# The inverse root mean squares of batches 1 to 3, refined on GpSimd between its table sums

## The edit

For batches 1 to 3 GpSimd adds the epsilon, makes the first guess and does three Newton steps, 14 dependent instructions, behind the 17th, 63rd and 108th sum of its table work. VectorE's and ScalarE's scaling wait for GpSimd's semaphore. VectorE keeps the refinement of batch 0, and its eight remaining token steps move to slots 10 and 11, the first of them to the front of slot 10.

```diff
+RMS_AFTER = (17, 63, 108)
...
+        POOL_STEPS = 14
+
+        def pool_rsqrt(b):
+
+            e, v, r, t = nc.gpsimd, rms_v[:, :], rms_r[:, :], rms_t[:, :]
+            c0 = POOL_STEPS * (b - 1)
+            e.wait_ge(sq, (b + 1) * 2 * TB)
+            e.tensor_scalar(v, ms[:, :], RMS_EPS, None, ALU.add).then_inc(rms_pool, 1)
+            e.wait_ge(rms_pool, c0 + 1)
+            e.tensor_scalar(r.bitcast(I32), v.bitcast(I32), -0.5, float(0x5F3759DF), ALU.mult, ALU.add)\
+                .then_inc(rms_pool, 1)
+            for k in range(2, POOL_STEPS, 4):
+                e.wait_ge(rms_pool, c0 + k)
+                e.tensor_tensor(t, r, r, ALU.mult).then_inc(rms_pool, 1)
+                e.wait_ge(rms_pool, c0 + k + 1)
+                e.tensor_tensor(t, t, v, ALU.mult).then_inc(rms_pool, 1)
+                e.wait_ge(rms_pool, c0 + k + 2)
+                e.tensor_scalar(t, t, -0.5, 1.5, ALU.mult, ALU.add).then_inc(rms_pool, 1)
+                e.wait_ge(rms_pool, c0 + k + 3)
+                e.tensor_tensor(r, r, t, ALU.mult).then_inc(rms_pool, 1)
+
+        def wait_rms(e, b):
+            if b:
+                e.wait_ge(rms_pool, POOL_STEPS * b)
+            else:
+                e.wait_ge(rms_ref, RSQRT + 2)
...
                             pool.wait_ge(lut_sum, n_sum)
+                            if n_sum in RMS_AFTER:
+                                pool_rsqrt(1 + RMS_AFTER.index(n_sum))
...
             def query_scale(b, k):
 
-                act.wait_ge(rms_ref, (RSQRT + 1) * (b + 1) + 1)
+                wait_rms(act, b)
...
                 elif n < 2 * TB:
                     t = n - TB
-                    dve.wait_ge(rms_ref, c0 + RSQRT)
+                    wait_rms(dve, b)
...
-                    if 8 <= u <= 11 and k in TOKEN_AT:
-                        j = len(TOKEN_AT) * (u - 8) + TOKEN_AT.index(k)
-                        token_step(j if j <= RSQRT else j + TB, m)
+                    if 10 <= u <= 11 and k in TOKEN_AT:
+                        j = len(TOKEN_AT) * (u - 10) + TOKEN_AT.index(k)
+                        if j < TB + 4:
+                            token_step(1 + RSQRT + TB + j, m)
```

More of the change, by code:

```diff
@@ L254, in build @@
         at_root = sem("at_root")
+        rms_pool = sem("rms_pool")
         wo_b_in = sem("wo_b_in")
@@ L1152, in token_step @@
                 kr = cd[:, :, QR + KR:DOWN]
-                c0 = (RSQRT + 1) * b + 2
                 n = k - 1 - RSQRT
                 if k == 0:
-                    dve.wait_ge(sq, (b + 1) * 2 * TB)
+                    dve.wait_ge(sq, 2 * TB)
                     nc.vector.tensor_scalar(rms_v[:, :], ms[:, :], RMS_EPS, None, ALU.add).then_inc(rms_ref, 1)
                 elif n < 0:
-                    cols = slice(AT_COLS if b else TB, AT_COLS + 2 * TB)
-                    rsqrt_step(k - 1, rms_ref, c0, both_v[:, cols], both_r[:, cols], both_t[:, cols])
+                    cols = slice(TB, AT_COLS + 2 * TB)
+                    rsqrt_step(k - 1, rms_ref, 2, both_v[:, cols], both_r[:, cols], both_t[:, cols])
                 elif n < TB:
-                    dve.wait_ge(rms_ref, c0 + RSQRT)
+                    wait_rms(dve, b)
                     nc.vector.tensor_scalar(cd[:, n, 0:QR], cd[:, n, 0:QR], rms_r[:, 2 * n:2 * n + 1], None, ALU.mult)\
```

## The computation

```python
def _rms_norm(x, w):
    return x * jax.lax.rsqrt(jnp.mean(x * x, axis=-1, keepdims=True) + EPS) * w
...
q_c = _rms_norm(x @ wq_down.T, q_norm_w)        # 192 columns
q_nope = (q_c @ wq_up.T).reshape(bs, seq_len, NH, D_NOPE)
kv_c = _rms_norm(x @ wkv_down.T, kv_norm_w)     # 64 columns
...
def _ghost_linear(x, idx, lut):
    w = lut[idx]
    return jnp.einsum('bsh,oh->bso', x, w)
```

## The kernel as it stood

| what | value |
|---|---|
| median of 3 runs | 791.73 us (790.97 to 792.04) |
| profiled execution, its own time | 788.41 us |
| its span | 786.6 us |
| TensorE matmul busy | 744.6 us (95%) |
| VectorE busy | 661.4 us (84%) |
| ScalarE busy | 586.2 us (75%) |
| GpSimd busy | 466.6 us (59%) |
| chain that ended last, by engine | PE 54%, issue 14%, ACT 13%, DVE 13% |

### Profiler output for the unedited kernel

One profiled execution on the slowest core, in us unless ns is written; L12 is line 12 of the kernel. 1 busy time (PEld: TensorE's weight loads), 2 busy tenths in 40 slices (PEclk: granted clock), 3 DMA queues, 4 the chain that ended last, 5 costly groups with the idle time before them and its releaser, 6 DMA issues.

```text
span 786.6 us, 15155 instructions
## 1 busy us (share of the span) xinstructions
PE 744.6 (95%) x4556; PEld 643.5 (82%) x4556; DVE 661.4 (84%) x2168; ACT 586.2 (75%) x1451; POOL 466.6 (59%) x392
## 2 busy tenths in 40 slices
PE   4789999999999999999999899999999999999998
PEld 4678888878888887878888788877888898898887
DVE  4878999998899998899998999996867888878643
ACT  3368999987999887999987799996537566684222
POOL 0569999999999999999999999990000000000000
PEclk9899999999999999999999999999999999999999
DMA  9832000001010000111000210000000000000000
GB/s 226 260 86 42 22 19 17 15 15 21 22 22 15 21 15 14 22 22 21 15 15 22 62 22 21 15 14 21 0 1 2 0 1 1 2 14 15 28 28 28
DMA packets 20656, 23.97 MB, mean 30 GB/s; under 512 B 6848, under 2 KB 15488, under 8 KB 20192
## 3 DMA queue, kind: packets, MB, share of 16 engines
q1 hardware_dynamic: 19072, 20.85, 10.6%
q0 software_dynamic: 624, 2.12, 0.8%
q10 hardware_dynamic: 880, 0.04, 0.1%
HBM read 11.46 MB, written 2.10 MB: 17 GB/s over the span
## 4 chain that ended last, share of the span: by engine, by line
PE 54%; issue 14%; ACT 13%; DVE 13%; DVEq 0%; ACTq 0%
PE bank L672 11%; PE bank L674 11%; PE bank L673 11%; ACT prob L910 6%; PE bank L1638 5%; ACT prob L890 2%; ACT pt_hi L919 2%; DVE pt_lo L1251 2%; DVE o_b L1257 2%; DVE bias_m L1200 2%; PE bank L1655 2%; PE bank L1666 1%; PE bank L1652 1%; PE bank L637 1%; PE bank L1668 1%
## 5 line engine op out<-in xcount | busy, mean ns | idle before, releaser
L823 POOL TENSOR_SCALAR hot<-raw_gu,lut 128x352 f32<-128x352 int32 x120 | 178.4, 1486 | 12.2
L829 POOL TENSOR_TENSOR total<-total,hot 128x352 f32<-128x352 f32 (+1 forms) x168 | 159.2, 947 | 14.0
L890 ACT ACTIVATE prob<-bank,bias_m 128x128 f32<-128x128 f32 (+3 forms) x256 | 135.9, 531 | 32.4 <-DVE bias_m L1200 31.9
L1200 DVE CUSTOM_DVE_ANT_0 bank<-bank,mask 128x128 f32<-128x128 f32 (+3 forms) x256 | 125.6, 494 | 19.0 <-issue 17.0
L910 ACT ACTIVATE prob<-prob,rden 128x128 f32<-128x128 f32 (+3 forms) x240 | 122.3, 554 | 6.9 <-DVE rden L1234 5.7
L1251 DVE TENSOR_TENSOR pt_lo<-bank,pt_hi 128x512 fp32r<-128x512 f32 x160 | 109.2, 682 | 12.8 <-ACT pt_hi L919 12.3
L1638 PE MATMUL bank<-ident,prob 128*128 128x128 f32 x640 | 98.9, 277 | 13.2 <-ACT prob L910 10.7
L919 ACT CAST pt_hi<-bank 128x512 fp32r<-128x512 f32 x160 | 94.5, 590 | 11.7 <-PE bank L1638 7.9
L1638 PEld LDWEIGHTS bank<-ident,prob 128*128 128x128 f32 x640 | 72.8, 140 | 31.1 <-ACT prob L910 23.7
L823 POOL TENSOR_SCALAR hot<-raw_dn,lut 128x352 f32<-128x352 int32 (+1 forms) x60 | 87.0, 1450 | 6.1
L672 PE MATMUL bank<-kt_hi,qt_hi 128*128 128x128 f32 (+3 forms) x256 | 86.7, 339 | 1.1 <-ACT prob L890 0.6
(11 more groups left out here) (213 smaller groups left out, 2033.2 us busy)
## 6 DMA issues: line engine op xcount, KB each, us to landing
o_b<-o_a SPq DMA_DIRECT2D x64, 128.0 KB, 2.2
x<-in_L_attn_a_x_dram SPq DMA_DIRECT2D x4, 512.0 KB, 8.2
wo_nat<-in_L_attn_a_wo_dram SPq DMA_DIRECT2D x1, 2048.0 KB, 13.8
out_dram<-x SPq DMA_DIRECT2D x16, 128.0 KB, 1.8
wqu<-in_L_attn_a_wq_up_dram SPq DMA_DIRECT2D x2, 768.0 KB, 8.3
wo_b<-wo_a SPq DMA_DIRECT2D x2, 512.0 KB, 4.4
wqr<-in_L_attn_a_wq_rope_dram SPq DMA_DIRECT2D x4, 192.0 KB, 7.1
raw_dn<-in_L_ffn_down_idx_dram POOLq DMA_DIRECT2D x1, 688.0 KB, 7.5
```

The lines of the kernel that those rows point to most:

```text
L823: nc.gpsimd.tensor_scalar((hot if v else total)[:, 0:n], raw[:, c:c + n], float(v), lut[:, v:v + 1], ALU.is_equal, ALU.mult).then_inc(lut_ ...
L829: nc.gpsimd.tensor_tensor(dst, total[:, 0:n], hot[:, 0:n], ALU.add).then_inc(lut_sum, 1)
L890: nc.scalar.activation(prob[:, n % 2, h, 0:w], bank[2 + h % 2][:, 0:w], ACT.Exp, bias=bias_m[:, n % 2, h:h + 1], scale=-1.0, accum_out=den ...
L1200: nc.vector.tensor_tensor_reduce(out=bank[2 + h % 2][:, 0:w], in0=bank[2 + h % 2][:, 0:w], in1=mask[:, TB * P - w:TB * P], scale=1.0, scal ...
```

## Measured

The edit hardly moved the run time (+0.34%).

The changed kernel took 794.62 us (median of 14 runs, 792.81 to 797.85) against 792.34 us for the kernel before (14 runs, 789.82 to 795.37): a ratio of 1.0034, 95% interval 1.0019 to 1.0049, or about 2.7 us slower. The forecast was 794.5 us.

What follows compares the result with a forecast made beforehand. VectorE's nearly full queue was taken to bound attention; its saving of most of 8 us is lost waiting for batch 3's roots, 3.7 us late, less some slack: net 2.8 us slower, 794.5 us, range 789.0 to 799.0.

Steps and rivals of the forecast that it cites:

- The cause: At batch 3's scaling: GpSimd's roots come late, the wait blocks VectorE's and ScalarE's queues and loses what VectorE saved earlier.
- The price of a refinement: On GpSimd, per batch: 14 dependent instructions at 0.2 to 0.45 us, likeliest near 0.28, so 4 us per refinement.
- The pile-up: In GpSimd's queue: the first two refinements push the third back, so all three must fit in 8.3 us.
- The lateness: At batch 3's scaling: roots ready near 352.7 us, some 3.7 us later than VectorE reached it before.
- The absorption: After batch 3's wait: later slack absorbs some of the delay, putting the net at about 2.8 us slower.
- What VectorE gave up: In VectorE's attention queue: twelve refinement steps, some 8 us in all, most of it off the time if nothing came back.

## Afterwards

### Why the prediction was right

The forecast was slower, 794.5 us, by a refinement of batch 3 that comes too late; the kernel took 794.62 us against 792.34 us, a ratio of 1.0034 (1.0019 to 1.0049). The mechanism was right; two steps of the sum were mis-sized and offset each other, so that the number came within 0.2 us is luck.

**The cause was the one named.** The main cause of the slowdown is a single wait for GpSimd in front of batch 3's scaling, the only one for its roots in the trace: VectorE idles there for 4.32 us, ScalarE for 3.17 us and TensorE, behind them, for 3.56 us. With batch 3's refinement alone moved three sums earlier in GpSimd's table work, the wait was gone and the kernel took 789.95 us, 4.7 us less than the change as made and 0.3% less than the kernel before. With it moved three sums later instead, the wait was 12.52 us and the time 801.19 us.

**The price of a refinement was right.** It was put at 0.28 us per dependent instruction and 4 us in all, worked out between a one-column memset and the sums of 320 and 352 columns. Measured, the 14 instructions ran from 346.69 to 350.59 us, 3.9 us, with starts 0.28 us apart. The spans alone, about 0.2 us each, would have given 2.9 us. The Trainium skill (Perfetto Trace Analysis, "GPSIMD Engine Instruction") advises timing GpSimd by the spacing of starts and not by the spans; the trace agrees, 0.28 against 0.20 us.

**The pile-up was right in kind.** The forecast said that the first two refinements push the third one back, so that three have to fit in the 8.3 us that batch 3 had left. Batches 1 and 2 had no wait; batch 2's roots were ready at 223.93 us, 1.5 us before VectorE asked for them, and batch 3's came 4.3 us too late.

**The lateness was too large.** Batch 3's roots were expected near 352.7 us, 3.7 us behind the 349.04 us at which VectorE took its refinement step before; they came at 350.59 us, 1.6 us behind it. GpSimd's 108th sum started at 345.64 us, 5.9 us later than before, and not the 8 us of two refinements: the table work began 1.0 us earlier in that execution (43.59 against 44.61 us), and it lost about 1 us less elsewhere. A margin read from one trace moves by such amounts: from the start of the table work to the first slot it was 25.5 us in the trace of the kernel before, 28.3 us in that of the changed kernel, and 27.4 to 28.1 us in those of its variants with the table work started at the same place.

**The absorption was wrong, and in the other direction.** The forecast let slack later in attention take back about 1 us of the delay. Next to none came back: the slot with the wait took 13.26 us, where it took 7.28 us with the refinement placed early, a loss of 6.0 us for a wait of 4.3 us, and of the 4.8 us by which, counted from the first slot, the one kernel was behind the other after that slot, 4.7 us were left at the end of attention. The other 1.7 us of the slot are best explained by TensorE's clock. After its pause the granted clock was 0.50 for 6.1 us, 1.2 instead of 2.4 GHz, and at the end of that stretch VectorE stood idle for 1.60 us, where it was 0.22 us without the pause. In the run with the wait of 12.52 us the clock stayed at 0.50 for only about 3 us, and there the slot lost 12.7 us, hardly more than the wait; the time grew by less than the wait did (6.6 against 8.2 us).

**What VectorE gave up did lie on the path.** The forecast said that most of about 8 us would come off if nothing came back. With the refinement of batches 1 to 3 left out on every engine the kernel took 785.97 us, a ratio of 0.9916 (0.9888 to 0.9945), some 6.7 us; VectorE's busy time fell by 6.8 us, from 661.4 to 654.6 us. In the two traces only 3.9 us of it show between the first and the last slot; the execution traced of the kernel before took 788.41 us, where the median is 792.34 us. Up to the wait the changed kernel had indeed gained 4.6 us from its first slot on; the wait took 6.15 us.

**What stays open.** Refining on GpSimd in time for every batch still came out 4 us slower than not refining at all (789.95 against 785.97 us). The same 14 instructions on data that nobody reads gave 788.08 us at the early places and 787.15 us ahead of the table work, with intervals too wide to say whether the instructions, the shift of the table work against VectorE, or the dependence costs it. In the traces the kernel that refines in time is level with the one that does not refine up to the end of batch 3's first scaling slot (282.0 against 282.4 us from the first slot) and loses 2.1 us only behind it, where the table work runs some 12 us later; that speaks for the shift and is not shown by a run that changes the shift alone.

### What to carry to other kernels

Work that is moved into an engine's free-running queue needs a place computed with its own length and with that of everything moved in ahead of it: here three refinements of 4 us each stood in a queue whose last place had 8.3 us to spare, and the last one alone turned a gain into a loss. Leave room for the two queues to shift against each other: here they did by 2.8 us between two traces. When a chain of waits suddenly shows a large share of an engine that was not in it, look for the one wait where the chain crosses over, and count the slot and not the wait: 4.3 us of waiting cost 6.0 us. Where a place can be moved by a constant, two runs on either side of it settle the cause.

### What the runs showed of the hardware that was not expected

- After TensorE had nothing to do for about 3.5 us, its granted clock was 0.50 for the next 6.1 us, and matmuls of 512 columns started 0.43 us apart there against 0.23 us at full clock; after a pause of 11.75 us in another run it was 0.50 for about 3 us. The longer pause had the shorter slow stretch.
- GpSimd's eight-column instructions last 0.20 us and start 0.28 us apart, whether they have one tensor input or two, while its 352-column sum takes 0.95 us: between 8 and 352 columns the span grows less than fivefold.
